# Local attention: ScalarE squares a tile's new keys in front of its copy of the last tile's turned keys

## The edit

In ScalarE's list of one slot, two neighbours change places. No instruction is added, removed or altered.

```diff
             exps(Tile(l, i, p, s, 2), 0)
             squares_q(Tile(l, i, p, s, 0))
             exps(Tile(l, i, p, s, 2), 1)
+            squares_k(Tile(l, i, p, s, 0))
             turned_k(Tile(l, i, p, s, 1))
-            squares_k(Tile(l, i, p, s, 0))
             values(Tile(l, i, p, s, 1))
```

## The program it belongs to

```python
qkv = shift_token(x) @ wqkv                     # x: (32, 256, 128)
q, k, v = split(qkv)                            # 8 heads of 64
q = l2norm(q) * qs                              # l2norm divides by the root of the sum of squares
k = l2norm(k) * ksc
q, k = rotary_xpos(q, k)
# window of 64: each query sees its own window and the one before
sim = einsum('bhwid,bhwjd->bhwij', bq * 8, bk)
attn = softmax(where(mask, -big, sim))
o = einsum('bhwij,bhwjd->bhwid', attn, bv)
x = x + o @ wo
```

## The kernel as it stood

| | |
|---|---|
| median of three runs | 1714.16 us |
| time of the profiled execution | 1715.42 us |
| span in its profile | 1713.6 us |
| mean granted TensorE clock | 0.99 |
| busy in the span: TensorE / VectorE / ScalarE / GpSimd | 94% / 85% / 77% / 68% |
| busy from 700 to 850 us, inside an attention stretch: the same four | 147.73 / 137.61 / 136.53 / 114.98 us of 150 |

### Its profile

How to read it: one execution, slowest core, us unless ns; L and a number is a source line. 1 busy time by engine, 2 the same in 40 slices (tenths; PEclk the granted TensorE clock), 3 DMA queues, 4 the chain that set the end, 5 groups by cost and what they waited for, 6 DMA issues and landing times. The chain is left out here.

```text
span 1713.6 us, 54722 instructions
## 1 busy us (share of the span) xinstructions
PE 1602.7 (94%) x18117; PEld 1100.4 (64%) x18117; DVE 1452.1 (85%) x3252; ACT 1312.7 (77%) x3620; POOL 1173.4 (68%) x1144
## 2 busy tenths in 40 slices
PE   5899989879999999999989998999999999998997
PEld 3566656546767776777766665766777676775664
DVE  4778888789999999999967768999999999996996
ACT  5889999848999999999972226999999999995221
POOL 2677777768777777777753326777777777775664
PEclk9999999989999999999999999999999999999999
DMA  3211111111111111111123321111111111113442
GB/s 112 65 46 56 55 49 52 48 47 42 44 40 40 43 34 43 46 34 43 41 63 93 94 71 33 45 42 38 43 35 41 46 34 43 44 34 87 120 122 84
DMA packets 201098, 93.80 MB, mean 55 GB/s; under 512 B 82578, under 2 KB 192060, under 8 KB 201020
## 3 DMA queue, kind: packets, MB, share of 16 engines
q1 hardware_dynamic: 201020, 92.80, 20.7%
HBM read 50.74 MB, written 25.23 MB: 44 GB/s over the span
## 5 line engine op out<-in xcount | busy, mean ns | idle before, releaser
L905 ACT ACTIVATE pr<-banks,nb,rr 128x128 f32<-128x128 f32 x1024 | 454.1, 457 | 22.7 <-DVE nb L974 19.1
L806 POOL TENSOR_TENSOR rr<-ss,half_neg 128x16 f32<-128x16 f32 x128 | 374.6, 2927 | 19.0 <-POOL ss L803 17.0
L823 POOL TENSOR_TENSOR pr<-pr,rl 128x512 f32<-128x512 f32 x256 | 266.9, 1043 | 100.9 <-DVE rl L936 100.9
L1281 ACT ACTIVATE f_g<-banks,b_s 128x512 f32<-128x512 f32 (+1 forms) x96 | 65.8, 685 | 202.7 <-PE banks L1365 193.5
L944 DVE TENSOR_REDUCE ss<-sq 128x16 f32<-128x1024 f32 x128 | 156.1, 1219 | 70.3 <-ACT sq L854 58.3
L905 ACT ACTIVATION_READ_ACCUMULATOR pr<-banks,nb,rr 128x1 f32 x1024 | 209.4, 205 | 0.0
L952 DVE TENSOR_REDUCE mx<-banks 128x8 f32<-128x1024 f32 x128 | 155.5, 1215 | 7.9 <-PE banks L1087 7.9
L814 POOL TENSOR_TENSOR krot<-ka,rr 128x512 f32<-128x512 f32 x128 | 134.5, 1051 | 22.0 <-POOL rr L806 11.7
L1033 PE MATMUL banks<-ident,pr 128*128 128x128 f32 x1024 | 140.7, 280 | 5.9 <-POOL pr L823 5.9
L1155 PE MATMUL banks<-pT,vt 128*64 128x64 f32 x3072 | 137.0, 224 | 0.0
L1138 PE MATMUL banks<-wo_s,oT 128*128 128x128 f32 x1024 | 136.3, 276 | 0.1
(11 more groups left out here) (126 smaller groups left out, 4192.2 us busy)
## 6 DMA issues: line engine op xcount, KB each, us to landing
ve<-vt SPq DMA_DIRECT2D x128, 128.0 KB, 2.2
hs<-y_d SPq DMA_DIRECT2D x128, 64.0 KB, 1.9
yt<-y_d SPq DMA_DIRECT2D x64, 128.0 KB, 2.1
y_d<-yn SPq DMA_DIRECT2D x64, 128.0 KB, 2.0
f_h<-y_d SPq DMA_DIRECT2D x128, 64.0 KB, 2.0
f_y<-y_d SPq DMA_DIRECT2D x64, 128.0 KB, 2.2
xa<-in_L_attn_x SPq DMA_DIRECT2D x32, 128.0 KB, 2.1
xr<-in_L_attn_x SPq DMA_DIRECT2D x32, 128.0 KB, 2.4
```

The lines of the kernel that those rows point to most:

```text
L806: nc.gpsimd.tensor_tensor(rr[:, r, :], ss[:, r, :], half_neg[:], ALU.pow).then_inc(T["rr"], 1)
L823: nc.gpsimd.tensor_tensor(pr[:, e], pr[:, e], rl[:, e].unsqueeze(2).broadcast_to([P, UH, P]), ALU.mult).then_inc(T[("ne", "no")[e]], 1)
L905: a = nc.scalar.activation(pr[:, e, j, :], bank[e][:, j * P:(j + 1) * P], ACT.Exp, bias=nb[:, X.t, UH * e + j:UH * e + j + 1], scale=rr[:, ...
```

## Timing with the edit

The kernel now needs 0.93% more time.

The kernel after the change takes 1729.68 us (median of four runs, 1727.57 to 1731.8), against 1713.93 us for the kernel before in the same comparison. The ratio is 1.0093, with a 95% interval of 1.008 to 1.0106: 15.75 us slower. The profiled execution took 1731.8 us, its span is 1730.0 us.

The account below looks back on a forecast made before the run. It took a ring of waits through the key copy, with no engine simply full, to bound the kernel. A loss of 0.23 us per slot over 128 tiles, about 29 us, gave 1743 us, range 1729 to 1760.

Parts of the forecast that it names:

- the later scores: TensorE's scores and transposes start about 0.48 us later, so ScalarE returns at about 808.62 instead of 808.14.
- the sums' earlier start: VectorE no longer waits 0.46 us for the square of the new keys, which held up the first exponential by 0.18 us.
- the ring: In the long attention stretches, waits from one tile's slot to the next, through the key copy, set the 8.2 us pace.
- the way by which the loss comes: Later scores and transposes, then two ScalarE copies, start the exponential at about 809.58 instead of 809.40: 0.18 us more per slot.
- the way that the prediction named second: VectorE's peak waits for the later scores instead of the sums, which can lose up to 0.48 us per slot.
- the way over the peak: VectorE's peak reduction now waits for TensorE's later scores instead of the sums; up to 0.48 us lost per slot.
- The stated bounds: Loss of 0.18 to 0.48 us per slot, likelier near the low end; over 128 tiles, 23 to 61 us.
- The slot that was read: One tile's slot on ScalarE, first exponential at 801.20 to the next tile's at 809.40, taken as 8.2 us.
- The way to the other side: If TensorE's own queue held the scores, 0.18 us freed per slot, about 1691 us; chance 0.07 for faster by over 0.2%.
- 0.18 us wait of the first exponential: On ScalarE, the first exponential was held up 0.18 us through the peak reduction, behind sums waiting for the square.

## Afterwards

### Why the prediction was right in direction and too high in size

**The cause.** The change makes the kernel 15.75 us slower because the square of k, now in front, delays the copy of the turned keys, and the scores on TensorE wait for that copy. With the same ScalarE order but scores that read the keys copied a slot earlier, the kernel took 1691.53 us instead of 1729.68. Behind the scores a ring of waits closes: VectorE's peak of the scores, the rest of VectorE's list, ScalarE's square of q, and ScalarE's stretch from there to the next key copy. A slot, one step of the loop in which every engine works its list once, went from 8.134 to 8.250 us by it.

**What was right.** The prediction said that the kernel gets slower. It moved the key copy back by a square's time of 0.48 us; from the square of q to the key copy it is 2.242 us before and 2.715 after, 0.473 more. It said that the later scores would bring ScalarE back later to the turned probabilities, which TensorE transposes behind the scores, and ScalarE's idle time there rose from 56.5 to 110.9 us. It said that the sums' earlier start frees the first exponential, which fell from 1.23 to 0.96 us after the copy that opens the slot (means over the first layer's loop). And it said that the peak would then wait for the scores; that wait rose from 7.9 to 78.2 us.

**What failed: that the scores waited for the key copy before the change.** The prediction saw the copy end at 806.04 and the scores start at 806.24, and from that it put the key copy on the ring. Ahead of the scores TensorE worked another part, the turn of the next input:

```profile
806.03 0.27 PE L1055 MATMUL banks<-ident,hs 128*128 128x128 f32 x1
806.24 0.41 PE L1076 MATMUL banks<-masks,ident_b 64*64 64x512 bf16 x4
```

The 0.21 us between these starts is what TensorE's list takes by itself: with the scores freed of the copy it is 0.20 or 0.21 us in every slot. Before the change it is 0.20 or 0.21 in 30 of 40 slots and 0.27 or 0.28 in the other ten, so the copy held the scores in about a quarter of them. After the change the scores start 0.09 or 0.10 us behind the end of the copy in all 40. What bound the kernel before was the ring over the square of k, VectorE's sums of the squares, and the peak: in the order before, with sums that read only the squares of q and so don't wait for the square of k, the kernel took 1691.07 us. In that ring the key copy stands only as ScalarE's work ahead of the square.

**What failed: the way by which the loss comes.** The prediction reckoned it over the turned probabilities, ScalarE's two copies of them and the first exponential, and got 0.18 us a slot. This way does not set the slot. The square of q, behind the first four exponentials, waits for VectorE in every slot before and after, and after the change about 0.20 us is to spare there. Alone this way would allow a slot of about 8.05 us, less than the 8.134 before (an estimate from the starts). The loss comes over the peak, the way that the prediction named second. It is read from the starts; no run cut one of the two ways alone.

**What was mis-sized: the way over the peak.** The prediction gave it up to 0.48 us, a whole square, and took 0.05 us for it on top of the 0.18. Before the change the peak started 1.663 us behind the scores, held by the sums; when it waits for the scores alone it starts 1.341 behind them. So it had 0.322 us to spare, and the scores had 0.045. The delay of 0.473 less these, and 0.010 that VectorE's list took more, is 0.116 us, and that is what the slot grew by. The stated bounds of 0.18 to 0.48 us a slot, 23 to 61 us in all, both lay above it. The time of 1729.68 us lies inside the range of 1729 to 1760 by 0.68 us, and that is luck: a loss of 23 us would be 1737 us, and no step of the prediction gives the lower end.

**The slot that was read.** From exponential to exponential it lasted 8.20 us; the mean of the loop is 8.134, because neighbours last 8.18, 8.11, 8.21 and 8.04 us from copy to copy. At a difference of 0.1 us a slot, one slot is too few.

**The way to the other side.** The prediction gave 1691 us for the case that TensorE's own queue and not the key copy held the scores. Before the change it did hold them in most slots, but the copy, moved back by 0.473 us, now ends after TensorE is ready for the scores, so the gain did not come. In the new order with the scores freed of the copy the time is 1691.53 us. That this is the number given is luck: the prediction took it from a 0.18 us wait of the first exponential, which is not on the ring, and the slot fell by 0.21 us.

**How gain and loss add up.** They don't add; the longer of two rings counts. Before, the ring over square, sums and peak sets the slot at 8.13 us: with the sums freed of the square the old order took 1691.07 us, 22 us less. The ring over key copy, scores and peak had about 0.37 us to spare, worked out from the starts. The exchange takes a square's time out of the first ring and puts it into the second, so most of the delay was swallowed by the spare time, and the slot ends at 8.25 us. In the new order the first ring no longer counts: freeing its sums left the time at 1730.64 us. With one more square in front of the key copy, and the square that the sums wait for behind it, nothing was swallowed: 1773.65 us, 0.49 us more a slot.

**The busy shares say nothing of this.** TensorE is busy for 94% of the span before, 93% after, and 94% with the sums freed at 1691 us. The Trainium skill, page "Perfetto Trace Analysis", section "Identifying the Most-Contended Engine", says that the busy share of matmuls is not a good measure of how close a kernel is to roofline, the peak rate. These runs agree that the share tells little: it moved by a point while the slot went from 7.92 to 8.25 us. The same page's section "Optimization Strategy" says to look for the gaps on the engine and the semaphore that ends each. Here the gap is 0.23 us ahead of the scores in the slot read after, and it is gone when they no longer wait for the key copy.

### What to carry to other kernels

When two neighbours in an engine's list change places, find for each the ring of waits that it stands in, and check each step of it: a part that starts long after what it needs is held by something else. The one that moves back lengthens its ring by the other's time, the one that moves forward shortens its own; the new slot is the longer of the two, and the spare time of the ring that did not bind must come off the loss. Measure that spare time over many slots of a loop. And before tuning the order of two results that are both waited for, ask whether one of them can be made a slot earlier: against the kernel before, taking either wait away was worth 22 us here, while their order moved 16. Those two kernels leave the norms of k, or the right keys, out of the answer; none that keeps them was built.

### What the runs showed of the hardware that was not expected

Two quite different cuts, the sums freed in the old order and the scores freed in the new one, end at the same slot of 7.92 us (40 slots in 316.94 and 316.93 us). In both the scores start 0.20 us in the mean behind the turn of the next input. That points to TensorE's own list as the next limit; no run shortened that list, so this was not tested.

The exponentials' mean duration rose from 457 to 465 ns with the change, 1,024 times, which looks like 8 us of loss. It is none: in the slot after they start at 805.89, 806.34, 806.77 and 807.21, no further apart than in the slot before (801.20, 801.65, 802.08, 802.52). In the two kernels at 1691 us the mean is 465 and 466 ns as well. The square and the key copy show the same: 0.61 us long each, and 0.47 us from start to start. The Trainium skill, page "Perfetto Trace Analysis", section "Optimizing Scalar/DVE Operations", says that the half of an instruction's access overhead in which its writes are acknowledged overlaps with the next instruction. These rows agree that records overlap, by 0.14 us, though they don't show what that time is; it is the distance of the starts that has a price. Why the durations grew was not tried.
